# Reordering the first four turns of a two-layer graph attention kernel

## The edit

It moves and splits waits, and changes where some results go:

- The two copies of the value bias row get a semaphore (s_v_row) and are issued behind the first weight; the query and key biases get another (s_qk_row) and are issued behind rows 4 to 7. Rows 8 to 11 are loaded ahead of the last three weights. VectorE scales v_row and makes all_equal in turn 2 and not before turn 0.
- The staged weight is scaled in place by GpSimd, just before its subtraction, and no more by ScalarE.
- In turns 0 to 3 the second piece goes to ps_o. The values of turns 1 to 3 no longer wait for that piece to be read out.
- Rows 4 and 5 are turned in turn 2 and rows 6 and 7 in turn 3, each ahead of the second piece, instead of at the end of turns 1 and 2. ScalarE normalises rows 4 to 7 ahead of its weight copy, and row 8 ahead of the second piece of turn 3.
- Turn 0's values wait for row 0 alone, the first piece of each block for all four rows of the block.

```diff
--- before.py
+++ after.py
@@ -116,6 +116,8 @@
         s_w_16 = sem("s_w_16")
         s_w_low = sem("s_w_low")
         s_small = sem("s_small")
+        s_v_row = sem("s_v_row")
+        s_qk_row = sem("s_qk_row")
         s_consts = sem("s_consts")
         s_beta = sem("s_beta")
         s_one_exp = sem("s_one_exp")
@@ -186,6 +188,10 @@
         def rows_of(k):
             return xin[:, k // BG % BLOCKS_IN, k % BG, :]
 
+        def qk_bank(t, j):
+
+            return ps_qk if j == 0 else ps_o if t < BG else ps_v
+
         def turned(k):
 
             return ps_s[:, k % BG, 0:D] if k < 2 * BG else ps_turn[:, 0:D]
@@ -275,27 +281,30 @@
 
             for k in range(BG):
                 load_rows(k)
-            for n in range(3):
-                load_weight(n)
-            sp.dma_start(beta_col[:, :], beta.unsqueeze(0).to_broadcast([P, 1])).then_inc(s_small, DMA)
+            load_weight(0)
+            sp.wait_ge(s_consts, 5)
+            for row in (0, HD):
+                sp.dma_start(rows32[row:row + 1, 0, :], v_bias.unsqueeze(0)).then_inc(s_v_row, DMA)
+            load_weight(1)
+            load_weight(2)
+            for k in range(BG, 2 * BG):
+                load_rows(k)
             with nc.allow_non_contiguous_dma(reason="384 biases, once"):
                 for n, b in enumerate((q_bias, k_bias)):
-                    sp.dma_start(qk_bias[:, n, :], b.rearrange("(m p) -> p m", p=P)).then_inc(s_small, DMA)
-            for row in (0, HD):
-
-                sp.wait_ge(s_consts, 5)
-                sp.dma_start(rows32[row:row + 1, 0, :], v_bias.unsqueeze(0)).then_inc(s_small, DMA)
+                    sp.dma_start(qk_bias[:, n, :], b.rearrange("(m p) -> p m", p=P)).then_inc(s_qk_row, DMA)
+            load_adj(0)
+            load_weight(3)
+            for k in range(2 * BG, 3 * BG):
+                load_rows(k)
+            sp.dma_start(beta_col[:, :], beta.unsqueeze(0).to_broadcast([P, 1])).then_inc(s_small, DMA)
             for dst, src in ((v_row[:, :], v1_bias), (o_row[:, :], o_bias)):
                 sp.dma_start(dst, src.unsqueeze(0).to_broadcast([P, D])).then_inc(s_small, DMA)
-            load_adj(0)
-            for k in range(BG, 2 * BG):
-                load_rows(k)
             load_adj(1)
-            for n in range(3, len(weights)):
+            for n in range(RING, len(weights)):
                 load_weight(n)
 
             def step(t):
-                if t + LOAD >= 2 * BG and layer_of(t + LOAD) is not None:
+                if t + LOAD >= 3 * BG and layer_of(t + LOAD) is not None:
                     load_rows(t + LOAD)
                 if t % BG == 0 and BG <= t and layer_of(t + BG) is not None:
                     load_adj(t // BG + 1)
@@ -340,6 +349,7 @@
             def weight_low(n):
 
                 pool.wait_ge(s_w_hi, n + 1)
+                nc.gpsimd.tensor_scalar(stage(n), stage(n), WSCALE, 0.0, ALU.mult, ALU.add).then_inc(s_w_16, 1)
                 pool.wait_ge(s_w_16, n - 1)
                 nc.gpsimd.tensor_tensor(flat(w16[:, FETCHED[n], 1, :, :]), stage(n), flat(w16[:, FETCHED[n], 0, :, :]),
                                         ALU.subtract).then_inc(s_w_low, 1)
@@ -422,7 +432,7 @@
             first_normaliser(0)
             first_normaliser(2)
             weight_low(2)
-            pool.wait_ge(s_small, 7 * DMA)
+            pool.wait_ge(s_small, 3 * DMA)
             nc.gpsimd.tensor_scalar(beta_col[:, :], beta_col[:, :], 1.0 / SCALES[0], 0.0, ALU.mult, ALU.add) \
                 .then_inc(s_beta, 1)
 
@@ -479,11 +489,6 @@
                 nc.scalar.activation(flat(w16[:, FETCHED[n], 0, :, :]), stage(n), ACT.Copy, scale=WSCALE) \
                     .then_inc(s_w_hi, 1)
 
-            def weight_scaled(n):
-
-                act.wait_ge(s_w_hi, n + 1)
-                nc.scalar.activation(stage(n), stage(n), ACT.Copy, scale=WSCALE).then_inc(s_w_16, 1)
-
             def normal_rows(k):
 
                 b, r = k // BG % 2, k % BG
@@ -521,7 +526,7 @@
                 if t % BG == 0 and j == 0 and t >= 2 * BG:
 
                     act.wait_ge(s_s, t - BG)
-                dst, src = qk16[:, t // BG % 2, which, 0, m, tokens], (ps_v if j else ps_qk)[:, tokens]
+                dst, src = qk16[:, t // BG % 2, which, 0, m, tokens], qk_bank(t, j)[:, tokens]
                 if layer_of(t) == 0:
                     nc.scalar.activation(dst, src, ACT.Identity, bias=qk_bias[:, which, m:m + 1]) \
                         .then_inc(s_qk_hi, 1)
@@ -575,7 +580,6 @@
             rows_high(2)
             weight_high(2)
             rows_high(3)
-            weight_scaled(2)
 
             def step(t):
                 if t < 0:
@@ -588,19 +592,20 @@
                     rows_high(t + SPLIT)
                 if t >= RING and layer_of(t + TURN) is not None:
                     normal_rows(t + TURN)
-                for k in {2: (4, 5), 3: (6, 7)}.get(t, ()):
-                    rows_high(k)
                 if layer_of(t) == 0:
                     values_high(t)
                     if exps:
                         exp_last(t - EXP)
                     qk_high(t, 0)
+                    for g in {2: (4, 5), 3: (6, 7)}.get(t, ()):
+                        rows_high(g)
+                    if t == 3:
+                        normal_rows(8)
                     qk_high(t, 1)
+                    for g in {1: (4, 5), 2: (6, 7)}.get(t, ()):
+                        normal_rows(g)
                     if t < RING:
                         weight_high(t + 3)
-                        weight_scaled(t + 3)
-                    for k in {1: (4, 5), 2: (6, 7), 3: (8,)}.get(t, ()):
-                        normal_rows(k)
                     if exps:
                         exp_first(t - EXP)
                 else:
@@ -669,7 +674,7 @@
                 which, m = divmod(tile, KT)
                 dve.wait_ge(s_qk_hi, 2 * t + j + 1)
                 dst, hi = (qk16[:, t // BG % 2, which, part, m, tokens] for part in (1, 0))
-                src = (ps_v if j else ps_qk)[:, tokens]
+                src = qk_bank(t, j)[:, tokens]
                 if layer_of(t) == 0:
                     nc.vector.scalar_tensor_tensor(dst, src, qk_bias[:, which, m:m + 1], hi,
                                                    ALU.add, ALU.subtract).then_inc(s_qk_lo, 1)
@@ -778,7 +783,7 @@
                 aggregate(k + 1)
             weight_low(0)
 
-            dve.wait_ge(s_small, 7 * DMA)
+            dve.wait_ge(s_v_row, 2 * DMA)
             nc.vector.tensor_scalar(bias_rows[:, :], rows32[:, 0, :], WSCALE, None, ALU.mult).then_inc(s_rows, 1)
             dve.wait_ge(s_rows, 2)
             low = slice(HD, HD + 1)
@@ -789,13 +794,20 @@
             weight_low(1)
             rows_low(2)
             rows_low(3)
+            dve.wait_ge(s_qk_row, 2 * DMA)
             nc.vector.tensor_scalar(qk_bias[:, :, :], qk_bias[:, :, :], WSCALE, None, ALU.mult).then_inc(s_qk_bias, 1)
-            nc.vector.tensor_scalar(v_row[:, :], v_row[:, :], WSCALE, None, ALU.mult).then_inc(s_qk_bias, 1)
-            dve.wait_ge(s_one_exp, 1)
-            nc.vector.tensor_scalar(all_equal[:, :], one_exp[:, :], ALL_EQUAL, None, ALU.mult).then_inc(s_all_equal, 1)
-            dve.wait_ge(s_qk_bias, 2)
-            dve.wait_ge(s_all_equal, 1)
+            dve.wait_ge(s_qk_bias, 1)
             dve.wait_ge(s_ones, 4)
+
+            def scale_late():
+
+                dve.wait_ge(s_small, 3 * DMA)
+                nc.vector.tensor_scalar(v_row[:, :], v_row[:, :], WSCALE, None, ALU.mult).then_inc(s_qk_bias, 1)
+                dve.wait_ge(s_one_exp, 1)
+                nc.vector.tensor_scalar(all_equal[:, :], one_exp[:, :], ALL_EQUAL, None, ALU.mult) \
+                    .then_inc(s_all_equal, 1)
+                dve.wait_ge(s_qk_bias, 2)
+                dve.wait_ge(s_all_equal, 1)
 
             def step(t):
                 if t < 0:
@@ -809,8 +821,6 @@
                         reciprocals(t - LATE)
                     if t >= RING:
                         rows_low(t + SPLIT)
-                    for g in {2: (4, 5), 3: (6, 7)}.get(t, ()):
-                        rows_low(g)
                     if late is not None:
                         normalise(t - LATE)
                     early = {0: (4, 5, 6, 7), 1: (8, 9), 2: (10, 11), 3: (12,)}.get(t, (t + STAT,))
@@ -824,7 +834,11 @@
                     qk_low(t, 0)
                     for g in early:
                         aggregate(g)
+                    for g in {2: (4, 5), 3: (6, 7)}.get(t, ()):
+                        rows_low(g)
                     qk_low(t, 1)
+                    if t == 2:
+                        scale_late()
                     if scored:
                         scores_free(k)
                         scores_and_tops(k, SHIFTED, HEADS, s_top_last)
@@ -885,12 +899,13 @@
                 return ins
 
             def project_values(k):
-                if k == 0:
-                    pe.wait_ge(s_hT_lo, 1)
```

(25 more changed lines are left out.)

## What the kernel has to compute

```python
# x: (64, 128, 384) f32, adj: (64, 128, 128) f32; 12 heads of 32
h = max(layernorm(x), 0)
q, k, v = h @ Wq + bq, h @ Wk + bk, h @ Wv + bv
scores = where(adj > 0, q @ k.T / sqrt(32) + beta * adj, -9e15)   # by head
x = x + softmax(scores) @ v
h = max(layernorm(x), 0)
q, k, v = h @ Wq1.T, h @ Wk1.T, h @ Wv1.T + bv1
scores = q @ k.T / sqrt(384) + 2 * adj                            # all-zero rows masked out
x = x + (softmax(scores) @ v) @ Wo1.T + bo1
```

## Baseline

| what | value |
|---|---|
| median of 3 runs (lowest, highest) | 1033.58 us (1031.8, 1033.97) |
| the profiled execution, its span | 1037.98 us, 1036.3 us |
| TensorE busy | 972.8 us (94%) |
| VectorE, ScalarE, GpSimd busy | 858.7, 878.3, 889.7 us |
| TensorE idle before the turned rows of turns 1, 2, 3 | 3.41 us each |
| TensorE busy from 16.6 to 53.6 us (37.0 us) | 25.7 us |
| TensorE busy from 80 to 154 us (74.0 us) | 73.9 us |

### One profiled run, no edit

One profiled execution on the slowest core, in us unless ns is written; L12 is line 12 of the kernel. 1 busy time (PEld: TensorE's weight loads), 2 busy tenths in 40 slices (PEclk: granted clock), 3 DMA queues, 4 the chain that ended last, 5 costly groups with the idle time before them and its releaser, 6 DMA issues.

```text
span 1036.3 us, 38717 instructions
## 1 busy us (share of the span) xinstructions
PE 972.8 (94%) x13888; PEld 647.7 (63%) x13888; DVE 858.7 (83%) x4428; ACT 878.3 (85%) x1870; POOL 889.7 (86%) x915
## 2 busy tenths in 40 slices
PE   3789999999999999998999999999999999999866
PEld 2446666566666666665566666666666666666543
DVE  5369999899999999988788888888888888888752
ACT  5579999899999999988888888888888888887651
POOL 3349999989999999999999998899988998898971
PEclk9899999999999999999999999999999999999965
DMA  8119999989999999998788889879779878777673
GB/s 285 51 35 175 195 192 187 191 173 187 194 180 204 184 197 190 186 189 161 158 164 156 160 154 151 161 149 157 147 163 155 159 149 147 148 133 126 126 129 77
DMA packets 459395, 166.44 MB, mean 161 GB/s; under 512 B 407106, under 2 KB 459204, under 8 KB 459204
## 3 DMA queue, kind: packets, MB, share of 16 engines
q1 hardware_dynamic: 459204, 163.96, 82.6%
HBM read 38.08 MB, written 25.17 MB: 61 GB/s over the span
## 4 chain that ended last, share of the span: by engine, by line
PE 71%; POOL 13%; DVE 4%; issue 4%; DMA 3%; SPq 2%; ACT 2%; DVEq 0%; POOLq 0%; ACTq 0%
PE ps_qk L882 28%; PE ps_v L882 23%; PE ps_o L955 8%; PE ps_turn L873 6%; PE ps_s L939 5%; POOL probs L391 3%; POOL probs L385 3%; DMA probsT<-probs 3%; POOL scores L372 3%; POOL y L397 1%; SPq L273 1%; DVE scores L699 1%; POOL rstd L361 1%; PE ps_v L879 1%; DMA o_row<-in_L_gnn_bo_dram 1%
## 5 line engine op out<-in xcount | busy, mean ns | idle before, releaser
L699 DVE CUSTOM_DVE_ANT_0 scores<-ps_s,bias 128x128 f32<-128x128 f32 x1536 | 342.4, 286 | 1.2 <-issue 1.1
L882 PE MATMUL ps_qk<-hT,w 128*128 128x512 f16 x1152 | 270.0, 379 | 0.0
L536 ACT ACTIVATE scores<-scores,log_top 128x128 f32<-128x128 f32 x768 | 237.4, 392 | 3.3 <-POOL log_top L379 2.6
L391 POOL TENSOR_TENSOR probs<-scores,probs 128x768 f16<-128x768 f32 x128 | 210.5, 1645 | 11.6 <-ACT probs L551 5.4
L882 PE MATMUL ps_v<-w,hT 128*128 128x384 f16 x1152 | 213.3, 332 | 2.7 <-issue 2.7
L385 POOL TENSOR_TENSOR probs<-scores,probs 128x768 f16<-128x768 f32 x128 | 210.9, 1648 | 5.5
L372 POOL TENSOR_TENSOR scores<-scores,top 128x768 f32<-128x768 f32 x128 | 188.1, 1469 | 20.4 <-DVE top L699 20.4
L882 PEld LDWEIGHTS ps_qk<-hT,w 128*128 128x128 f16 x1152 | 112.9, 98 | 122.8 <-issue 0.9
L882 PEld LDWEIGHTS ps_v<-w,hT 128*128 128x128 f16 x1152 | 114.4, 100 | 71.1 <-issue 8.9
L882 PE MATMUL ps_v<-hT,w 128*128 128x256 f16 x1152 | 146.9, 273 | 1.8 <-DVE vals L660 1.6
L955 PE MATMUL ps_o<-vals,probsT 128*128 128x33 f16 x4608 | 137.9, 178 | 5.7 <-DMA probsT<-probs 5.2
(11 more groups left out here) (72 smaller groups left out, 1413.3 us busy)
## 6 DMA issues: line engine op xcount, KB each, us to landing
xin<-in_x_dram SPq DMA_DIRECT2D x64, 192.0 KB, 3.2
x<-y SPq DMA_DIRECT2D x64, 192.0 KB, 3.8
xin<-x SPq DMA_DIRECT2D x64, 192.0 KB, 3.3
out_dram<-y SPq DMA_DIRECT2D x64, 192.0 KB, 3.6
adj_in<-in_adj_dram SPq DMA_DIRECT2D x32, 256.0 KB, 3.7
probsT<-probs SPq DMA_TRANSPOSE x256, 4.1
scores<-in_L_gnn_Wv_dram SPq DMA_DIRECT2D x2, 576.0 KB, 6.3
scores<-in_L_gnn_Wq_dram SPq DMA_DIRECT2D x2, 576.0 KB, 7.3
```

The lines of the kernel that those rows point to most:

```text
L391: nc.gpsimd.tensor_tensor(probs[:, k % 2, 1, SHIFTED:HEADS], scores[:, k % RING, SHIFTED:HEADS], probs[:, k % 2, 0, SHIFTED:HEADS], ALU.su ...
L536: ins = nc.scalar.activation(t, t, ACT.Exp, bias=log_top[:, k % RING, j:j + 1])
L699: ins = nc.vector.tensor_tensor_reduce(scores[:, k % RING, h, :], ps_s[:, j, P * u:P * (u + 1)], bias[:, k // BG % 2, k % BG, :], SCALES[l ...
L882: ins = nc.tensor.matmul(dst, stationary(a, t), moving(b, t), start=(row is None and t == 0 and n == 0), stop=(t == KT - 1 and n == 2))
```

## A guess before measuring

Turns 0 to 3, the first 56 us, were taken as bound by chains of waits, not TensorE's work. Gains 1.8 + 2 + 6.8 + 1 = 11.6 us, less 1 us, gave 1023 us, range 1019 to 1028.

## Measured

Run time went down by 1.2%.

The changed kernel takes 1020.79 us (median of 4 runs, 1020.5 to 1022.18) against 1033.43 us before (median of 4): a ratio of 0.9883 with a 95% interval of 0.9866 to 0.9900, so 12.6 us or 1.2% less. The prediction's range of 1019 to 1028 us holds it.

A forecast was written before the change was run, and what follows sets the result against it.

The forecast's parts named there:

- The bias row on its own semaphore wins 1.8 us: Before turn 0: bias row ready by about 11.5, turning of rows 2 and 3 holds TensorE, turn 0 begins near 15; 1.8 us.
- The second piece in ps_o wins 2 us before turn 1: Before turn 1: the 2.48 us wait for the subtraction out of ps_v goes with the second piece in ps_o; 2 us.
- Two of three waits for turned rows go: Turns 1 to 3: two of TensorE's three 3.41 us idle gaps go, 6.8 us; first products after them run faster, about 1.
- The third wait stays: Row 8: its normaliser stands behind a scaling and subtraction on GpSimd; TensorE waits about 3.5 us again, nothing won.
- 1 us off for transfers and GpSimd's longer work: Deducted from the summed gain: 1 us for transfers in the new order and GpSimd's longer work.
- The feared late query and key biases: Biases behind eight rows and three weights start ScalarE's and VectorE's turn 0 some 10 us later; slower outcome given 0.03.

## Looking back

### Why the prediction was right

**The main cause.** The kernel became 12.6 us faster for the most part because TensorE no longer stands idle at the end of turns 1 and 2, waiting for rows that ScalarE normalises behind the copy and the scaling of a weight. Before, it waited 3.41 us there each time and ran the transposes and the next products at a granted clock of about 0.6; the two turns are 4.5 and 5.5 us shorter now. With ScalarE's old order, its scaling and the old place of the transposes put back together, the waits of 3.4 us returned, turn 8 started 10.2 of the 12.7 us later, and the kernel took 1028.9 us against 1020.8. With ScalarE's part put back but the transposes left between two products, it took 1019.2 us and turn 8 started even 1.3 us earlier: placing the transposes so that TensorE has a product to run meanwhile is enough. So, nearly, is ScalarE's new work without the place: with only the old place of the transposes put back, the kernel took 1021.8 us and turn 8 started 0.6 us later. Either takes away most of what the waits cost, and what the second brings on top is within the scatter.

Step by step, as the prediction had them, with the lengths of the turns in the two traces:

- *The bias row on its own semaphore wins 1.8 us, as the transposes of rows 2 and 3 then hold turn 0.* The mechanism is right: turn 0 started 1.33 us earlier, directly behind those transposes, which themselves started 0.69 us later than before. Too narrow, though: with the transfers put back, turn 8 came 2.6 us later, because the wait had stood ahead of all of VectorE's early work, not only ahead of turn 0. ScalarE then read out the first values 2.42 us later, when VectorE had scaled the query and key biases, and not when the product was there.
- *The second piece in ps_o wins 2 us before turn 1.* Turn 0 shortened from 9.18 to 6.43 us, 2.75 us, in part by the bias row. With the pieces back in ps_v the waits of 2.48, 1.11 and 1.38 us before turns 1 to 3 were there and turn 8 came 1.67 us later. The size is near the forecast, but three waits make it up, not one.
- *Two of three waits for turned rows go: 6.8 us, and 1 us from the faster first products.* The waits went, 6.8 us, but the rest was too small. From the start of turns 2 and 3 to the first product into ps_qk it was 2.88 and 2.65 us before the change and 1.62 and 1.63 after it, 2.3 us won where 1 was forecast. And the sum left out the transposes, which held TensorE for 1.30 and 1.34 us before and for 0.65 each now: 1.3 us more, about half of it from the clock and half because both rows are now ready (at full clock, but right behind a wait, they held it for 0.94 and 0.98 us). Together this is 10.4 us against 7.8.
- *The third wait stays, about 3.5 us, nothing won.* Right in cause and wrong in size. It was 4.06 us, 0.65 us longer than before; the three transposes behind it held TensorE for 0.97 us instead of 0.69, and turn 4 took 7.82 us instead of 7.02, so 1.7 us were lost. The cause is shown: with the normaliser of row 8 moved ahead of the weight on GpSimd the wait fell to 0.50 us and turn 8 started 5.6 us earlier. GpSimd's scaling, estimated at 1.2 to 2.5 us, took 1.16.
- *1 us off for transfers and GpSimd's longer work.* No row shows a loss by transfers; GpSimd's share is the 1.7 us above. The feared late query and key biases held nothing: VectorE scaled them at 17.36 us without a wait, and ScalarE, which had waited 3.31 us for them before, did not.

The sum by rows is 1.33 + 2.75 + 10.4 - 1.7 = 12.8 us, where the starts of turn 8 give 12.7, against 10.6 forecast net; it reached the end, since turns 5 to 7 take 19.3 us in both. That the time came within 2.2 us of the 1023 forecast is in part luck: a term 2.6 us too small was partly offset by the 1.7 us lost at row 8, for which, with the transfers, only 1 had been taken off. What the granted clock gives back is the size that the sum had most wrong. In the changed kernel it was 1.00 from 18.8 to 37.3 us, TensorE then did nothing for 4 us, and it was 0.50, the lower of its two levels of 1.2 and 2.4 GHz, from 41.3 to 45.6 us. The Trainium skill, "TensorE: Matmul & The Clock Gate", section "What's actually happening", says that a gate lets through half of the 2.4 GHz pulses when the array has been idle. The trace agrees: nine value products took 3.08 us there and 1.63 us at 1.00.

Putting parts back one at a time misleads here. The old place of the transposes, the scaling on ScalarE, the second piece in ps_v and the old order of the transfers, each put back alone, cost 0.59, 0.63, 1.67 and 2.64 us at turn 8, 5.5 us together, less than half of 12.7. The old place and the piece in ps_v took part of their loss out of the wait for row 8 (2.42 and 2.52 us, 4.06 without), and above all the new place and ScalarE's new work each do without the other.

### What to carry to other kernels

Put work that waits for another engine between two pieces of work that do not, rather than at the end of a turn: this alone was worth 11.4 us here, and with it in place speeding up the producer added nothing. Speeding up the producer alone, by a shorter queue and an earlier turn in it, had been worth 9.6 (7.1 by the medians). When one wait goes, look at what else hangs on the queue that took over the work: a normaliser of 2 us behind a weight's 3.5 us on GpSimd cost 5.6 us. And when several changes aim at one wait, put them back in pairs as well as singly.

### What the runs showed of the hardware

One short instruction of VectorE ended when GpSimd's instruction beside it did, in both kernels. Scaling six columns of biases took 1.40 us before the change, from 19.08 to 20.48 us, where GpSimd's subtraction ended at 20.46; in the changed kernel it took 0.38 us, from 17.36 to 17.74, where GpSimd's scaling ended at 17.72:

```profile
16.56 1.16 POOL L352 TENSOR_SCALAR scores<-scores 128x1152 f32<-128x1152 f32 x1 [7.89 <-ACT w L489]
...
17.36 0.38 DVE L798 TENSOR_SCALAR qk_bias<-qk_bias 128x6 f32<-128x6 f32 x1
17.80 2.37 POOL L354 TENSOR_TENSOR w<-scores,w 128x1152 f16<-128x1152 f32 x1
```

GpSimd's subtraction took 3.10 us before and 3.34 us with the transfers put back, where VectorE split a weight beside it, and 2.37 us elsewhere. Where the scaling of weights was put back on ScalarE, so that GpSimd had no instruction beside it, VectorE's same instruction took 0.16 us, in all three such runs:

```profile
17.58 0.16 DVE L804 TENSOR_SCALAR qk_bias<-qk_bias 128x6 f32<-128x6 f32 x1
```

The Trainium skill, "SBUF — State Buffer", section "Who interferes with whom", says that VectorE and GpSimd share a pair of ports, and that where a VectorE instruction needs it too, the one that issues first holds it for its whole instruction and the other waits. The trace agrees: 0.16 us alone, 0.38 and 1.40 us beside GpSimd, ending with it. In the kernel before this was no trifle: ScalarE waited for the end of the 1.40 us.

The length of TensorE's wait alone does not tell what the clock does next. A wait of 2.52 us before row 8 (second pieces back in ps_v) was followed by a turn 4 of 5.79 us, all at full clock, and one of 2.42 us (old place of the transposes) by one of 7.48 us at a mean clock of 0.77. With the old place and ScalarE's old order, waits of 2.25 and 2.21 us were followed by products at half clock in turns 2 and 3, and the third, of 2.21 us, was not.

In turn 0 the profile gives a granted clock of 1.00, yet the nine value products took from 2.16 to 3.09 us in these traces, against 1.63 in later turns at 1.00. There the duration of a product tells its speed, and the clock's row does not.
